# Edge count matrix of a graph layer: tiles of 20 destinations, one chunk per turn, blocks of 125 sources

## The chip, the cores and the metric

The kernel runs on one core of a Trainium2 chip. Its time is the device time of one execution in microseconds (us); less is better. A core has five engines with their own instruction streams: TensorE (PE, matrix products; PEld is its loading of weights), VectorE (DVE), ScalarE (ACT), GpSimd (POOL) and SyncE (SP, which issues DMAs). They synchronize by semaphores.

## The reference

Two layers on 3125 nodes with 256 features and 50000 edges. In each layer, a message passing part over the edges, a mixing part and experts. The change concerns the message passing of the first layer, six steps of a gated graph network:

```
for _ in range(6):
    h = jnp.maximum(node_feats @ W1.T + b1, 0.0) @ W2.T + b2
    msg = jax.ops.segment_sum(h[src], dst, num_segments=n_nodes)
    gx = msg @ W_ih.T + b_ih
    gh = node_feats @ W_hh.T + b_hh
    ...                      # gates r, z, n from gx and gh
    node_feats = (1.0 - z) * n + z * node_feats
```

The edges come sorted by destination, and the destinations are drawn as 3125 u^2, u uniform: low destinations have many edges (about 48 chunks of 125 edges meet the first 40 destinations), high ones few.

## The kernel before

The sum over edges is a product with a matrix A of counts, A[source, destination] = number of edges. It is built once, in `adjacency`, stored in DRAM as bf16 (`a_dram`, 128 sources x 25 blocks x 3200 destinations) and read again in each of the six steps by `gated_graph`.

**setup.** The edges lie in 400 chunks of 125 (one edge per partition). A source is split into its block (`src >> 7`) and its place in the block (`src & 127`). `hot_lo[e, w, c]` is 1 where the edge's place is w: the stationary operand of the count matmuls. `edge_at` is destination * 25 + block. For each tile of 40 destinations (80 tiles, `NDT`) the range of chunks that meet it is worked out on VectorE (lines 346 to 364), made even and at least four long, sent through DRAM and kept in `ranges`.

**adjacency.** Three engines walk through the same 80 tiles, in an outer loop of eight (`NM`) with ten tiles written out in its body. In a tile each engine loads the next tile's range into two registers (`fetch`, line 697) and loops over its chunks, two a visit:
- VectorE (`marks`, line 748) compares `iota_at` (1000 columns: two halves of 25 blocks x 20 destinations) with each chunk's `edge_at - tile_at`, into one of four slots of `hot_at`.
- TensorE (`visit`, line 784) multiplies each chunk's `hot_lo` with the two halves of 500 columns, into two banks; pairs of banks alternate between tiles. A tile ends with a matmul of zeros (line 809). Between the first visit and the rest it sums columns of finished tiles by a matmul with ones (line 792), which gives the degrees.
- ScalarE evicts the two banks to `a_cols` (line 831), with row sums in `edge_sum` that later tell whether a count can be too large for bf16. After five tiles SyncE stores `a_cols` (line 713) and the degrees (line 715).

The count 1032 of matmuls in the trace is 258 visits x 2 chunks x 2 halves.

**norm_transpose** normalizes the nodes and transposes them; it runs between setup and adjacency.

**gated_graph.** 42 steps (six times seven groups of 448 destinations). In each, SyncE loads five pieces of A (128 x 5 blocks x 448, line 901) into three buffers, VectorE widens them to fp32r (line 1018) into two, and TensorE multiplies them with the nodes' messages (line 950). SyncE issues a load once VectorE has widened the piece three before it.

Of the kernel before, what the change touches and what calls it, by code (L numbers as in the profile page):

```python
# [18 lines left out]
F32 = mybir.dt.float32  # L19
F32R = mybir.dt.float32r  # L20
BF16 = mybir.dt.bfloat16
# [25 lines left out]
KT = NP // 128  # L47
# [6 lines left out]
NCP = NCH + PAD  # L54
SLOTS = 4
# [4 lines left out]
NOWHERE = 1e6  # L60
STEPS = 6
# [21 lines left out]
def build(nc, A, out, debug=None):  # L83
# [28 lines left out]
    with top:  # L112
# [15 lines left out]
        deg_dram = nc.dram_tensor("deg_dram", (TC + NP,), F32).ap()  # L128
# [3 lines left out]
        range_dram = nc.dram_tensor("range_dram", (NDT, 2), I32).ap()  # L132
# [8 lines left out]
        with ExitStack() as ctx:  # L141
            nf = sb(ctx, "nf", [128, KD, NP])
            with ExitStack() as ctx_adj:
                hot_lo = sb(ctx_adj, "hot_lo", [EC, 128, NCP], BF16)
                edge_at = sb(ctx_adj, "edge_at", [EC, NCP])
                tile_at = sb(ctx_adj, "tile_at", [EC, NDT])
                iota_at = sb(ctx_adj, "iota_at", [EC, HALVES * KT * DH], F16)
                ranges = sb(ctx_adj, "ranges", [1, NDT + 1, 2], I32)
                hots = (hot_lo, edge_at, tile_at, iota_at, ranges)
                phase(setup, A, sems, sb, x_rows, ident, iota_w, src_t, rel0, base_row, rounds_t, eps_t,  # L150
                      base_dram, span_dram, chunk_dram, range_dram, hots)
                phase(norm_transpose, "n0", sems, sb, x_rows, ident, eps_t, bank, nf, False)
                phase(adjacency, sems, sb, bank, hots, a_dram, deg_dram, crowded_t, x_slots)
# [58 lines left out]
def setup(nc, A, sems, sb, x_rows, ident, iota_w, src_t, rel0, base_row, rounds_t, eps_t,  # L212
# [8 lines left out]
    with ExitStack() as ctx:  # L221
# [16 lines left out]
        src_lo_i = sb(ctx, "src_lo_i", [EC, NCH], I32)  # L238
        src_lo = sb(ctx, "src_lo", [EC, NCP], BF16)
        src_hi_i = sb(ctx, "src_hi_i", [EC, NCH], I32)  # L240
# [5 lines left out]
        meets = sb(ctx, "meets", [NDT, NCH])  # L246
        bounds_i = sb(ctx, "bounds_i", [NDT, 2], I32)
        bounds = sb(ctx, "bounds", [NDT, 2])
        tile_i = sb(ctx, "tile_i", [EC, NDT], I32)
        first = sb(ctx, "first", [NDT, 1])  # L250
        last = sb(ctx, "last", [NDT, 1])
        even = sb(ctx, "even", [NDT, 1], I32)
        range_i = sb(ctx, "range_i", [NDT, 2], I32)
        with nc.Block() as block:
# [8 lines left out]
            def _(sp):  # L263
# [16 lines left out]
                sp.dma_start(range_dram, range_i[:, :]).then_inc(range_out, 16)  # L280
                sp.wait_ge(range_out, START + 16)
                sp.dma_start(ranges[:, 0:NDT, :], range_dram.rearrange("(o t) k -> o t k", o=1)).then_inc(range_in, 16)
# [3 lines left out]
            def _(pool):  # L286
                nc.gpsimd.memset(src_lo[:, NCH:], -1.0)
                nc.gpsimd.iota(up_i[:, :], pattern=[[1, NCH]], base=1, channel_multiplier=0)
                nc.gpsimd.iota(bounds_i[:, :], pattern=[[DW, 2]], base=0, channel_multiplier=DW)
                nc.gpsimd.iota(tile_i[:, :], pattern=[[-DW * KT, NDT]], base=0, channel_multiplier=0)  # L290
                nc.gpsimd.iota(iota_i[:, :], pattern=[[1, W]], base=0, channel_multiplier=0)
                nc.gpsimd.iota(starts_i[:, :], pattern=[[W, MAXROUNDS]], base=0, channel_multiplier=0)
                nc.gpsimd.memset(ranges[:, NDT, :], 0)
# [9 lines left out]
            def _(dve):  # L303
# [8 lines left out]
                def table(part):  # L312

                    for w in range(part * 32, part * 32 + 32):
                        nc.vector.tensor_scalar(hot_lo[:, w, :], src_lo[:, :], float(w), None, ALU.is_equal)
# [10 lines left out]
                nc.vector.tensor_scalar(src_lo_i[:, :], src_t[:, :], 127, None, ALU.bitwise_and)  # L326
                then(nc.vector.tensor_scalar(src_hi_i[:, :], src_t[:, :], 7, None, ALU.arith_shift_right))
                nc.vector.tensor_copy(src_hi[:, :], src_hi_i[:, :])
                dve.wait_ge(iota_done, START + 1)
                then(nc.vector.tensor_copy(src_lo[:, 0:NCH], src_lo_i[:, :]))  # L330
# [15 lines left out]
                then(nc.vector.tensor_scalar(meets[:, :], ends_bc[:, 0, :], bounds[:, 1:2], None, ALU.is_lt))  # L346
                then(nc.vector.scalar_tensor_tensor(out=meets[:, :], in0=ends_bc[:, 1, :], scalar=bounds[:, 0:1],
                                                    in1=meets[:, :], op0=ALU.is_ge, op1=ALU.mult))
                nc.vector.tensor_tensor(up[:, :], up[:, :], meets[:, :], ALU.mult)
                then(nc.vector.tensor_tensor(down[:, :], down[:, :], meets[:, :], ALU.mult))  # L350
                nc.vector.tensor_reduce(last[:, :], up[:, :], AX, ALU.max)
                then(nc.vector.tensor_reduce(first[:, :], down[:, :], AX, ALU.max))
# [3 lines left out]
                nc.vector.tensor_copy(range_i[:, 0:1], first[:, :]).then_inc(tiles_done, 1)  # L356

                then(nc.vector.scalar_tensor_tensor(out=last[:, :], in0=last[:, :], scalar=1.0, in1=first[:, :],
                                                    op0=ALU.add, op1=ALU.subtract))
# [303 lines left out]
def adjacency(nc, sems, sb, bank, hots, a_dram, deg_dram, crowded_t, x_slots):  # L663
# [7 lines left out]
    with ExitStack() as ctx:  # L671
# [8 lines left out]
        edge_sum = sb(ctx, "edge_sum", [128, NDT * HALVES])  # L680
        bad = sb(ctx, "bad", [128, NDT * HALVES])
        bad_row = sb(ctx, "bad_row", [128, 1])
        deg = sb(ctx, "deg", [1, 2, TC])
        p_bad, p_deg = bank[7], bank[6]

        def begin(eng, tag):
# [2120 lines left out]
```

## Time and profile before

| | |
|---|---|
| median of three runs | 4265.12 us (4263.03 to 4272.1) |
| profiled execution | 4288.9 us |
| span of its profile | 4287.0 us |
| PE busy | 3770.9 us, 88% of the span, 19431 matmuls |
| DVE busy | 2588.5 us, 60% |
| ACT busy | 1499.6 us, 35% |
| POOL busy | 781.9 us, 18% |
| DMA | 302.47 MB, mean 71 GB/s |

The stages by time from the span's start: setup to 42 us, norm_transpose to 75, adjacency to 475, linear attention to about 640, gated_graph to about 2290, and then the second half of the layer and the second layer. The page's busy shares are averages over all of these. PE's share for adjacency alone is 324.1 us of the 390 from 76 to 466. Register operations, branches and waits are not counted as busy; they have rows of their own when one line of the code is asked for.

### The profile page before, as it was taken

How to read it: one execution, taken by the hardware profiler on the slowest of the kernel's cores; microseconds unless marked ns; L12 is line 12 of the kernel's file. 1: busy time of each engine (PE TensorE's matmuls, PEld its weight loads, DVE VectorE, ACT ScalarE, POOL GpSimd, SP SyncE). 2: the span in 40 equal slices, each digit the busy share in tenths (PEclk: the TensorE clock that was granted, in tenths of full speed). 3: DMA queues.
4: the chain of work that ended last, by engine and by line, in shares of the span. 5: the costliest groups of instructions: out<-in, count | busy, mean ns of one | idle time of the engine just before them, and what ended most of it. 6: DMA issues, size and time to landing. Idle time of an engine off the chain costs nothing. (4 is left out here: it accounts for less than half of the span.)

```text
span 4287.0 us, 63922 instructions
## 1 busy us (share of the span) xinstructions
PE 3770.9 (88%) x19431; PEld 3115.3 (73%) x19432; DVE 2588.5 (60%) x4981; ACT 1499.6 (35%) x3667; POOL 781.9 (18%) x611
## 2 busy tenths in 40 slices
PE   2888878999999999999996799697999999339995
PEld 1444446989989899898995688455888888338884
DVE  7766485555565555655555555545777776436665
ACT  0123221121121211211111444345887773125552
POOL 0000000000000000000000200006888883041110
PEclk9999898999999999999998899898999999569998
DMA  3123212323323233232330211003333331421112
GB/s 110 24 60 72 64 45 86 90 68 87 88 71 87 75 87 87 71 88 75 87 87 13 73 31 31 28 25 77 91 90 89 88 88 36 166 72 36 36 37 106
DMA packets 318721, 302.47 MB, mean 71 GB/s; under 512 B 108504, under 2 KB 294045, under 8 KB 317807
## 3 DMA queue, kind: packets, MB, share of 16 engines
q1 hardware_dynamic: 258437, 226.34, 18.9%
q0 software_dynamic: 56288, 65.77, 5.8%
q10 hardware_dynamic: 3722, 6.88, 0.5%
q8 instruction: 151, 2.47, 0.2%
q14 instruction: 123, 1.01, 0.1%
HBM read 244.73 MB, written 53.75 MB: 70 GB/s over the span
## 5 line engine op out<-in xcount | busy, mean ns | idle before, releaser
L950 PE MATMUL bank<-a_wide,parts 128*128 128x448 f32 x4200 | 871.8, 367 | 0.0
L950 PEld LDWEIGHTS bank<-a_wide,parts 128*128 128x128 f32 x4200 | 786.6, 188 | 76.2 <-issue 10.7
L2083 POOL DMA_INDIRECT rows<-h_dram,src_t x400 | 523.0, 1308 | 123.2 <-issue 108.6
L2199 ACT ACTIVATE hot<-eq,ea 125x80 f32<-125x80 f32 x1600 | 413.3, 350 | 0.0
L910 POOL TENSOR_TENSOR nf_g<-nf,nf_g 128x896 fp32r<-128x896 f32 x42 | 94.5, 2250 | 1623.1 <-ACT nf_g L1110 1623.1
L1018 DVE CAST a_wide<-a_cols 128x2240 fp32r<-128x2240 bf16 x210 | 274.4, 1323 | 141.2 <-PE bank L950 141.2
L959 PE MATMUL bank<-nf_g,whh 128*128 128x448 f32 x1512 | 338.5, 368 | 0.0
L959 PE MATMUL bank<-msg,wc 128*128 128x448 f32 x1512 | 337.5, 367 | 0.0
L748 DVE TENSOR_SCALAR hot_at<-iota_at,edge_at,tile_at 125x1000 f16 x516 | 256.4, 545 | 130.8 <-PE bank L784 84.2
L2125 PEld LDWEIGHTS bank<-prod,hot 125*80 125x80 f32 x2400 | 295.3, 150 | 53.7 <-issue 0.7
L2125 PE MATMUL bank<-prod,hot 125*80 125x128 f32 x2400 | 328.4, 273 | 0.0
L784 PE MATMUL bank<-hot_at,hot_lo 125*128 x1032 | 277.6, 395 | 31.2 <-DVE hot_at L748 21.7
L959 PEld LDWEIGHTS bank<-nf_g,whh 128*128 128x128 f32 x1512 | 284.1, 188 | 26.2
L959 PEld LDWEIGHTS bank<-msg,wc 128*128 128x128 f32 x1512 | 284.2, 188 | 26.0
L1115 ACT ACTIVATE msg<-bank 128x448 fp32r<-128x448 f32 x84 | 41.2, 542 | 702.9 <-PE bank L950 702.9
L2655 DVE TENSOR_TENSOR w_up<-w,w_up 128x912 fp32r<-128x912 f32 x168 | 184.8, 1101 | 126.6 <-ACT w_up L2605 126.6
L2122 PE MATMUL bank<-prod,hot 125*80 125x256 f32 x800 | 245.9, 389 | 1.3 <-DVE prod L2272 1.3
L1066 DVE TENSOR_TENSOR msg<-bank,msg 128x448 fp32r<-128x448 f32 x84 | 48.6, 620 | 308.8 <-ACT msg L1115 308.8
L784 PEld LDWEIGHTS bank<-hot_at,hot_lo 125*128 x1032 | 140.7, 149 | 120.5 <-issue 92.8
L2552 PE MATMUL bank<-w_up,x_t 128*128 128x456 f32 (+1 forms) x1008 | 223.2, 375 | 3.2 <-DVE w_up L2655 2.7
L2272 DVE TENSOR_TENSOR prod<-rows,bank 125x384 f32<-125x384 f32 x400 | 219.1, 548 | 0.0
L1646 PE MATMUL bank<-h,ew 128*128 128x448 f32 x1008 | 214.4, 367 | 1.3 <-DVE h L1783 1.3
(376 smaller groups left out, 5763.0 us busy)
## 6 DMA issues: line engine op xcount, KB each, us to landing
a_cols<-a_dram SPq DMA_DIRECT2D x210, 560.0 KB, 4.2
a_dram<-a_cols SPq DMA_DIRECT2D x16, 1250.0 KB, 7.9
w<-in_w SPq DMA_DIRECT2D x4, 2728.0 KB
deg_bc<-deg_dram SPq DMA_DIRECT2D x42, 224.0 KB, 3.2
gate_bc<-gate_dram SPq DMA_DIRECT2D x42, 224.0 KB, 3.3
x_b<-x_slots SPq DMA_DIRECT2D x56, 132.0 KB
x_slots<-no_rows SPq DMA_DIRECT2D x1, 7168.0 KB
rows<-h_dram,src_t POOLq DMA_INDIRECT x400
```

Source lines behind the costliest of these rows:

```text
L748: ins = nc.vector.tensor_scalar(slot[:, c, :], iota_at[:, :], edge_at[:, bass.ds(u + c, 1)], tile_at[:, bass.ds(t, 1)], ALU.subtract, ALU. ...
L784: ins = nc.tensor.matmul(to[h], lo, slot[:, c, h * KT * DH:(h + 1) * KT * DH], start=start and c == 0, stop=False, skip_group_check=True)
L950: ins = nc.tensor.matmul(p_msg[f][:, 0:GW], parts[:, m, c * HB + k, f * 128:(f + 1) * 128], a_wide[u % 2][:, k, :], start=(c == 0 and k == ...
L959: ins = nc.tensor.matmul(out_p[:, 0:GW], w_m[:, k, part * D + f * 128:part * D + (f + 1) * 128], x_o[:, k, :], start=(start and c == 0), s ...
L1018: nc.vector.tensor_copy(a_wide[u % 2][:, :, :], a_cols[u % 3][:, :, :]).then_inc(a_done, 1)
L1646: ins = nc.tensor.matmul(to[f][:, 0:GW], w_p[:, m, k, f * 128:(f + 1) * 128], x_p[:, i % 2, k, :], start=start and c == 0, stop=stop and c ...
L2083: nc.gpsimd.indirect_dma_start(out=rows[n % ITC][:, :], out_offset=None, in_=h_dram, in_offset=bass.IndirectOffsetOnAxis(ap=src_t[:, n:n + ...
L2122: nc.tensor.matmul(to[:, 0:4, :], hot[:, b, j, 0, :], p[:, 0:8:2, :], start=(j == 0), stop=False, skip_group_check=True)
L2125: ins = nc.tensor.matmul(to[:, 4 + c:8:3 - c, :], hot[:, b, j, 1 + c, :], p[:, 1:4 + 2 * c:2 + 2 * c, :], start=False, stop=(j == UC - 1 a ...
L2199: ins = nc.scalar.activation(hot[:, q % 2, j, m, :], eq[:, q % 2, j, :], ACT.Copy, scale=ea4[:, q * UC + j, m:m + 1])
L2272: nc.vector.tensor_tensor(slots[:, 2:8, :].rearrange("p (c a) u -> p c a u", a=2), xs1, w_cd, ALU.mult)\
L2552: ins = nc.tensor.matmul(p_h[i][:, 0:cut.stop - cut.start], x_t[x][:, n % 2, k, :], w_up[w][:, k, cut], start=(c == 0), stop=(c == len(ter ...
```

## The change

In setup the source's block is `src // 125`, made with a multiplication and a rounding constant, and its place runs from 0 to 124. `hot_lo` gets a row 125 of ones, so row 125 of every block of A counts all edges of that block to a destination. Ranges are worked out for 160 tiles of 20 destinations, at least three chunks each, without rounding to even.

In adjacency a tile is 20 destinations wide (500 columns, one bank), and four banks are used in turn. A turn is one chunk: one mark of 500 columns and one matmul. The first and the last turn of a tile are written out and have buffers of their own (`hot_first`, `hot_last`), so the matmul of zeros is gone; the turns between run in the loop with four slots (`hot_mid`). ScalarE shifts the edge table for each pair of tiles (`edge_rel`), so that a mark subtracts nothing. The degree matmuls of the loop are gone: after the last store, the rows 125 are read back from DRAM as 125 x 640, and two matmuls and a reduction give the degrees and the check on large counts. POOL's memset of `a_cols` is gone. adjacency now runs before norm_transpose. gated_graph reads and uses 125 partitions of A where it used 128.

```
+SPB = 125
+KT = -(-N // SPB)
+SPAN = 3
+NHT = NDT * HALVES
...
+                nc.gpsimd.memset(hot_lo[:, SPB + 1:, :], 0.0)
+                nc.gpsimd.memset(hot_lo[:, SPB, :], 1.0)
...
-                then(nc.vector.tensor_scalar(meets[:, :], ends_bc[:, 0, :], bounds[:, 1:2], None, ALU.is_lt))
...
+                for h in range(HALVES):
+                    ins = nc.vector.tensor_scalar(meets[:, h, :], ends_bc[:, 0, :], bounds[:, h + 1:h + 2], None, ALU.is_lt)
+                then(ins)
...
+                def marks(j, slot, u):
+                    h = j % HALVES
+                    return nc.vector.tensor_scalar(slot, iota_at[:, h * HW:(h + 1) * HW], edge_rel[:, j // HALVES % RELS, bass.ds(u, 1)],
+                                                   None, ALU.is_equal)
...
             @block.tensor
-                        for h in range(HALVES):
-                            ins = nc.tensor.matmul(to[h], lo, slot[:, c, h * KT * DH:(h + 1) * KT * DH],
-                                                   start=start and c == 0, stop=False, skip_group_check=True)
-                    ins.then_inc(used, 1)
...
-                    with pe.Fori(first + 2, past, 2) as u:
-                        visit(to, u, False)
-                    nc.tensor.matmul(to[0][:, 0:2], nil[:, :], nil[:, 0:2], start=False, stop=True,
-                                     skip_group_check=True).then_inc(acc_mm, 1)
...
+                    for j in range(2 * TH):
+                        t = g * (2 * TH) + j
+                        first, past = tile_range(pe, at, j)
+                        to = bank[j % RING][:, 0:HW]
+                        pe.wait_ge(cols_done, START + t - RING + 1)
+                        pe.wait_ge(first_done, START + t + 1)
+                        turn(to, hot_first[:, j % RING, :], first, True, False).then_inc(first_used, 1)
+                        fetch(pe, at, j + 1, t + 1)
+                        with pe.Fori(first + 1, past - 1) as u:
+                            v, slot = mid_slot(pe, turns)
+                            pe.wait_ge(mid_done, START + v + 1)
+                            turn(to, slot, u, False, False).then_inc(mid_used, 1)
+                            pe.reg_add(turns, turns, 1)
+                        pe.wait_ge(last_done, START + t + 1)
+                        turn(to, hot_last[:, j % RING, :], past - 1, False, True).then_inc(acc_mm, 1)
+                pe.wait_ge(cols_done, START + NHT)
+                pe.wait_ge(cut_done, START + 1)
+                pe.wait_ge(rows_in, START + 16)
+                for n in range(2):
+                    nc.tensor.matmul(p_deg[n][0:CUTS, 0:half], cut_sum[:, :], by_cut[:, n * half:(n + 1) * half], start=True, stop=True)\
+                      .then_inc(deg_mm, 1)
...
             @block.scalar
+                    nc.scalar.activation(edge_rel[:, b, :], edge_at[:, :], ACT.Identity, bias=tile_at[:, bass.ds(t, 1)], scale=1.0)\
+                      .then_inc(rel_done, 1)
...
             @block.sync
+                counts = a_dram[SPB:SPB + 1, :, :]
+                sp.dma_start(by_cut[:, :], counts.rearrange("o k (c n) -> (o k c) n", c=CUTS)).then_inc(rows_in, 16)
+                sp.wait_ge(deg_done, START + 2)
+                sp.dma_start(deg_dram.rearrange("(c n) -> c n", c=CUTS), deg[:, :]).then_inc(deg_out, 16)
...
 def gated_graph
-                            sp.dma_start(a_cols[u % 3][:, :, :], a_dram[:, c * HB:(c + 1) * HB, cols]).then_inc(a_in[u % 3], 16)
+                            sp.dma_start(a_cols[u % 3][0:SPB, :, :], a_dram[0:SPB, c * HB:(c + 1) * HB, cols]).then_inc(a_in[u % 3], 16)
...
-                                        p_msg[f][:, 0:GW], parts[:, m, c * HB + k, f * 128:(f + 1) * 128],
-                                        a_wide[u % 2][:, k, :], start=(c == 0 and k == 0 and m == 0),
+                                        p_msg[f][:, 0:GW], parts[0:SPB, m, c * HB + k, f * 128:(f + 1) * 128],
+                                        a_wide[u % 2][0:SPB, k, :], start=(c == 0 and k == 0 and m == 0),
```

In the program, TensorE's loop over visits stands like this before, in adjacency (L784 is `visit`, L787 the counter, L807 the loop over chunks; ISA and REGISTER_ALU are register steps, which also carry the waits):

```order
L807 ISA
L784 REGISTER_ALU
L784 ISA
L784 MATMUL bank<-hot_at,hot_lo 128x500
L784 ISA
L784 MATMUL bank<-hot_at,hot_lo 128x500
L784 ISA
L784 MATMUL bank<-hot_at,hot_lo 128x500
L784 ISA
L784 MATMUL bank<-hot_at,hot_lo 128x500
L787 ISA
L807 COMPARE_AND_BRANCH
```

The same loop after; L807 is now the matmul of a turn, L818 the loop, L822 the counter:

```order
L818 ISA
L807 REGISTER_ALU
L807 ISA
L807 MATMUL bank<-hot_mid,hot_lo 128x500
L822 ISA
L818 COMPARE_AND_BRANCH
L807 ISA
L807 MATMUL bank<-hot_last,hot_lo 128x500
```

One matmul stands where four stood, among the same register steps and branch; the step out of the loop is followed by the last turn's step and matmul.

The head of a tile on TensorE after, from the range's register step to the entry into the loop (L718 is `fetch`, L721 the range, L815 the wait for the first mark and a free bank):

```order
L721 ISA
L815 REGISTER_ALU
L807 ISA
L807 MATMUL bank<-hot_first,hot_lo 128x500
L718 ISA
L718 TENSOR_LOAD ranges
L718 ISA
L718 TENSOR_LOAD ranges
L818 ISA
L818 UNCONDITIONAL_BRANCH
```

There are 160 of these heads in place of 80. Each has the two register loads that a tile had before, and one matmul in front of them instead of four.

## Rows read from the trace of the kernel before

**Rows 1.** Timeline of PE, adjacency's first and last matmuls (start us, us, group)

```profile
83.49 1.88 PE L784 MATMUL bank<-hot_at,hot_lo 125*128 x4 [10.65 <-DVE hot_at L748]
...
463.55 0.17 PE L809 MATMUL bank<-nil 1*128 1x2 bf16 x1
```

**Rows 2.** Groups of instructions, 76 to 476 us (busy us, mean ns, idle before)

```profile
L784 PE MATMUL bank<-hot_at,hot_lo 125*128 x1032 | 277.6, 395 | 31.2 <-DVE hot_at L748 21.7 <-issue 4.8
L748 DVE TENSOR_SCALAR hot_at<-iota_at,edge_at,tile_at 125x1000 f16 x516 | 256.4, 545 | 130.8 <-PE bank L784 84.2 <-issue 43.4
L784 PEld LDWEIGHTS bank<-hot_at,hot_lo 125*128 x1032 | 140.7, 149 | 120.5 <-issue 92.8
...
L792 PE MATMUL bank<-a_cols,one_col 128*1 128x200 bf16 x425 | 49.2, 256 | 37.9 <-issue 36.2 <-ACT deg L837 1.7
```

**Rows 3.** Timeline of weight loads inside a long tile

```profile
117.50 0.63 PEld L784 LDWEIGHTS bank<-hot_at,hot_lo 125*128 x4 [0.53 <-issue]
118.67 0.64 PEld L784 LDWEIGHTS bank<-hot_at,hot_lo 125*128 x4 [0.54 <-issue]
```

**Rows 4.** Sequencer's instructions of lines 807 and 697 (ns min/median/max, first and last start)

```profile
L807 PEldq COMPARE_BRANCH x178: 67/207/218, 87.2 to 462.5; - x178
...
L697 PEldq TENSOR_LOAD <-ranges x162: 295/301/1106, 80.7 to 461.1; - x162
```

**Rows 5.** Timeline of PE, ends of five sparse tiles, first and last

```profile
369.64 0.17 PE L809 MATMUL bank<-nil 1*128 1x2 bf16 x1
...
381.59 0.17 PE L809 MATMUL bank<-nil 1*128 1x2 bf16 x1
```

**Rows 6.** Line 697 in 307 to 312 us; engines' windows (clock, DMA share, GB/s last)

```profile
L697 PEldq TENSOR_LOAD <-ranges x2: 930/941/952, 308.3 to 309.4; - x2
...
308.00:309.00 1.00, 0.81 (x4) 0.30 (x3) 0.99 (x2) 1.00 (x3) 0.00 (x0) 1.00 1.00 270
```

**Rows 7.** Timeline of DVE at adjacency's start

```profile
76.56 7.33 DVE L748 TENSOR_SCALAR hot_at<-iota_at,edge_at,tile_at 125x1000 f16 x8 [4.21 <-issue]
```

**Rows 8.** Timeline of DVE in setup, ranges of the tiles

```profile
23.19 0.42 DVE L346 TENSOR_SCALAR meets<-ends_bc,bounds 80x400 f32<-80x400 f32 x1 [0.38 <-DMA ends_bc<-chunk_hi_dram]
23.65 0.63 DVE L347 SCALAR_TENSOR_TENSOR meets<-ends_bc,bounds,meets 80x400 f32<-80x400 f32 x1
```

**Rows 9.** Timeline: ranges through DRAM in setup; adjacency's last store, next stage's start

```profile
28.02 0.31 SPq L280 DMA_DIRECT2D range_dram<-range_i  x1
30.89 0.21 SPq L282 DMA_DIRECT2D ranges<-range_dram  x1
...
465.27 0.55 SPq L713 DMA_DIRECT2D a_dram<-a_cols  x1
...
475.32 0.31 POOL L499 MEMSET vb<- 128x256 f32 x1 [394.85 <-POOLq L96]
```

**Rows 10.** Weight loads of lines 950 and 2102 (ns min/median/max, first and last start)

```profile
L950 PEld LDWEIGHTS bank<-a_wide,parts x4200: 185/188/191, 699.1 to 2285.8; 128*128 128x128 f32 x191
...
L2102 PEld LDWEIGHTS bank<-ea,fw x100: 180/182/283, 2936.4 to 3566.8; 24*128 24x128 f32 x100
```

**Rows 11.** Windows: one load of a_cols; the 125-row load of line 2059; page's issues

```profile
1024.00:1027.00 3.00, 3.00 (x16) 2.76 (x16) 0.00 (x0) 0.00 (x0) 0.00 (x0) 1.00 0.64 194
2930.00:2932.00 2.00, 0.00 (x0) 0.00 (x0) 0.00 (x0) 0.00 (x0) 2.00 (x1) 0.50 0.32 117
...
a_cols<-a_dram SPq DMA_DIRECT2D x210, 560.0 KB, 4.2
```

**Rows 12.** Timeline of gated_graph: casts of A's pieces (DVE) and their loads (SP)

```profile
787.30 1.33 DVE L1018 CAST a_wide<-a_cols 128x2240 fp32r<-128x2240 bf16 x1 [2.96 <-PE bank L950]
803.98 1.60 SPq L901 DMA_DIRECT2D a_cols<-a_dram  x2
818.11 1.33 DVE L1018 CAST a_wide<-a_cols 128x2240 fp32r<-128x2240 bf16 x1 [0.34 <-PE bank L950]
822.34 1.33 DVE L1018 CAST a_wide<-a_cols 128x2240 fp32r<-128x2240 bf16 x1 [2.90 <-PE bank L950]
```

More of the change, by code:

```diff
@@ L60 @@
 NOWHERE = 1e6
+ROUNDER = 1.5 * 2 ** 23
 STEPS = 6
@@ L312, in table @@
                 def table(part):
-                    for w in range(part * 32, part * 32 + 32):
+                    for w in range(part * 32, min(part * 32 + 32, SPB)):
                         nc.vector.tensor_scalar(hot_lo[:, w, :], src_lo[:, :], float(w), None, ALU.is_equal)
@@ L351, in _ @@
-                nc.vector.tensor_reduce(last[:, :], up[:, :], AX, ALU.max)
-                then(nc.vector.tensor_reduce(first[:, :], down[:, :], AX, ALU.max))
+                for h in range(HALVES):
+                    ins = nc.vector.tensor_scalar(meets[:, h, :], ends_bc[:, 0, :], bounds[:, h + 1:h + 2], None, ALU.is_lt)
+                then(ins)
+                for h in range(HALVES):
+                    ins = nc.vector.scalar_tensor_tensor(out=meets[:, h, :], in0=ends_bc[:, 1, :], scalar=bounds[:, h:h + 1],
+                                                         in1=meets[:, h, :], op0=ALU.is_ge, op1=ALU.mult)
@@ L354, in _ @@
+                then(ins)
+                for h in range(HALVES):
+                    nc.vector.tensor_tensor(up_met[:, h, :], up[:, :], meets[:, h, :], ALU.mult)
+                    ins = nc.vector.tensor_tensor(down_met[:, h, :], down[:, :], meets[:, h, :], ALU.mult)
+                then(ins)
+                nc.vector.tensor_reduce(last[:, :], up_met[:, :, :], AX, ALU.max)
+                then(nc.vector.tensor_reduce(first[:, :], down_met[:, :, :], AX, ALU.max))
                 then(nc.vector.tensor_scalar(first[:, :], first[:, :], -1.0, float(NCH), ALU.mult, ALU.add))
@@ L355, in _ @@
                 then(nc.vector.tensor_scalar(first[:, :], first[:, :], float(NCH - 1), None, ALU.min))
-                nc.vector.tensor_copy(range_i[:, 0:1], first[:, :]).then_inc(tiles_done, 1)
-                then(nc.vector.scalar_tensor_tensor(out=last[:, :], in0=last[:, :], scalar=1.0, in1=first[:, :],
-                                                    op0=ALU.add, op1=ALU.subtract))
-                then(nc.vector.tensor_scalar(last[:, :], last[:, :], float(PAD), None, ALU.max))
-                then(nc.vector.tensor_copy(even[:, :], last[:, :]))
@@ L365, in _ @@
+                nc.vector.tensor_tensor(range_i[:, :, 1], first[:, :], last[:, :], ALU.add).then_inc(tiles_done, 1)
                 table(2)
@@ L738, in _ @@
             @block.vector
             def _(dve):
[L740 to L751 removed]
+                at, turns = begin(dve, "dve")
@@ L761, in _ @@
-                dve.wait_ge(cols_done, START + NDT * HALVES)
-                nc.vector.tensor_scalar(bad[:, :], edge_sum[:, :], float(EXACT), None, ALU.is_ge).then_inc(bad_done, 1)
+                        with dve.Fori(first + 1, past - 1) as u:
+                            v, slot = mid_slot(dve, turns)
+                            dve.wait_ge(mid_used, START + v - (SLOTS - 1))
+                            marks(j, slot, u).then_inc(mid_done, 1)
+                            dve.reg_add(turns, turns, 1)
@@ L811, in _, with turn @@
-                with pe.Fori(0, NM) as g:
-                    for j in range(2 * TT):
-                        counts(g, g * (2 * TT) + j, j)
-                pe.wait_ge(cols_done, START + NDT * HALVES)
-                pe.wait_ge(deg_done, START + NM * 2)
-                degrees(1, 0, 1).then_inc(deg_mm, 1)
+                at, turns = begin(pe, "pe")
+                def turn(to, slot, u, start, stop):
+                    return nc.tensor.matmul(to, hot_lo[:, :, bass.ds(u, 1)].rearrange("p w o -> p (w o)"), slot, start=start, stop=stop,
+                                            skip_group_check=True)
```

253 lines of the change are left out of this document (115 added, 138 removed).

## The prediction

> **What bounds the kernel now.** I read the windows by stage first, to see how much of the span this change can touch, and then the groups of instructions of the stage that counts edges. That stage runs from about 75 to 475 us. TensorE starts its first count matmul at 83.49 and its last at 463.55 [rows 1]: 380.1 us of a profiled span of 4287.0. The rest of the kernel reads the matrix that it leaves, but is not rewritten.
>
> In this stage TensorE issues 1032 matmuls of 500 columns and VectorE writes 516 marks of 1000 columns [rows 2]. 516 is 258 visits of two chunks each. I counted the same 516 from the reference's sorted destinations, which makes the list of the tiles' ranges trustworthy. VectorE waits 84.2 us of it for TensorE to give a slot back, TensorE only 21.7 us for VectorE, so VectorE is not the pace. But TensorE's array is not either: its weight loads stand idle 92.8 us for "issue", that is for nothing but their own instruction stream [rows 2]. Inside a long tile this shows plainly: four loads in 0.63 us, 0.53 us of nothing, four loads again, and a new visit every 1.17 us [rows 3]. So the pace is TensorE's sequencer: register arithmetic, the wait, the loop's branch. Its branch alone takes 207 ns in the median (67 when it falls through), and each tile fetches its range with two register loads of 0.30 us during which the queue gets nothing new [rows 4].
>
> In the sparse tiles (two visits each) five tiles end between 369.64 and 381.59: (381.59 - 369.64)/4 = 2.99 us a tile [rows 5]. As a test of the two prices: 80 x 2.99 + 98 x 1.17, for the 98 visits beyond two a tile, is 354 us; the other 26 of the 380 are stores' slow register loads (below), seven turns of the outer loop and a slow start. The stage is explained to a few per cent by issue prices alone.
>
> **What a turn costs.** A visit issues four matmuls; after the change a turn issues one. Four loads start within 0.63 - 0.15 = 0.48 us (the group's length less one load, [rows 2, 3]), so 1.17 - 0.48 = 0.69 us of a visit is machinery: counter, compare and branch, register step, wait, address. The changed loop has the same machinery, row for row (first fences of the section on the change), around one matmul instead of four. A turn in the loop therefore costs 0.68 to 0.75 us; I take 0.71. The bounds: not under 0.55 (one branch of 207 ns and four register steps), not over 0.85.
>
> The Trainium skill's page "Advanced Engine Details and Errata", section "Control Flow Timing", gives a compare-and-branch about 108 ns; the trace has 207 ns for the taken one [rows 4]. By the page a turn would be about 0.61 us and the sum 13 us smaller; the trace decides.
>
> A tile of 20 destinations keeps what a tile of 40 had: the two register loads, the entry into the loop and the way out. From 2.99 us I take off three further matmul issues in each of two visits (2 x 0.41 to 0.48) and one semaphore wait of its own (0.10), and add the last turn outside the loop (0.15): 2.1 to 2.3 us. I take 2.28, the upper end, since the four-load burst overlaps its register steps with full queues. Bounds 2.0 and 2.7.
>
> **The sum for the stage.** From the same inputs: 160 tiles of 20 destinations, each at least three turns, 608 turns in all (33 in the first tile; 118 tiles have the least, three). Three turns are inside the price of a tile, so 608 - 480 = 128 further loop turns remain.
> - Tiles: 160 x 2.28 = 365 us.
> - Further turns: 128 x 0.71 = 91 us.
> - Outer loop, seven turns of about 0.5: 4 us.
> - Slow register loads. While a store of a_cols runs, its DMA engines are busy (share 1.00), and a load of the range takes 0.94 us instead of 0.30 [rows 4, 6]. That is 16 stores before and after, but tiles are shorter, so more loads fall into each: I take three per store instead of two, 15 x 3 x 0.64 = 29 us, plus 2 us at the start while x_slots is filled.
> Together 491 us where 380 stood: +111 us. The 85 us fewer of array work (608 matmuls for 1032) and the 425 degree matmuls (49.2 us busy, [rows 2]) buy nothing, since the sequencer that feeds them does not get shorter. VectorE's half-size marks (at most its 545 ns of now) hide: its loop has the same kind of machinery, and it runs up to four slots ahead. ScalarE has one eviction and half a 125x404 activation per tile, well under 1.5 us beside 2.28. Four banks in place of two pairs relax waits that cost TensorE little: 21.7 us in all and mostly at the start.
>
> **Around the stage.**
> - Start: the first mark lay 4.18 us under POOL's memset of a_cols (8 marks in 7.33 us, [rows 7]) and TensorE waited for that memset; both are gone. ScalarE must make the first shifted edge table instead. -5 us.
> - Setup: VectorE's chain on the ranges now does two halves: one more of 0.42 and one of 0.63 [rows 8], two more products and twice the length in two reductions, five small operations fewer; the sources' blocks take two more operations, the tables three fewer. +3 us, -0 to +5.
> - Tail: now the last store is issued at 465.27, the phase over at 475.32 [rows 9]. After it, one row of the matrix must come back from DRAM, then a reduction or matmul, a copy, and a DMA of the degrees. A small round from DRAM takes 30.89 - 28.02 = 2.9 us [rows 9]; two of them and 1.5 us of compute follow the store's landing, and one DMA of 2 us that ran beside it is gone: +8 us (5 to 12).
> - norm_transpose only changes its place.
> Sum: 111 - 5 + 3 + 8 = +117 us. Against the profiled execution, 4288.9 us (4287.0 of span and 1.9 around it), 4406; the median of the runs is 4265.12, 24 us lower, and I carry the difference over: 4382 us.
>
> **Message stage.** gated_graph now uses 125 rows of weights, not 128. A load of 24 rows takes 182 ns where 128 rows take 188 [rows 10], so 4200 loads gain at most 4200 x 0.15 ns, under 1 us. Its loads of a_cols are the risk. One takes 3 x 0.64 = 1.92 us of all 16 DMA engines [rows 11]. A load over 125 partitions later in this kernel holds the share at 0.32, five engines of 16 [rows 11]. On five engines one load takes 1.92 x 16/5 = 6.1 us. The two issued at 803.98 must be there for the casts at 818.11 and 822.34 [rows 12]: with 4.2 - 1.9 = 2.3 us of latency (4.2 us from issue to landing now, [rows 11]) they land at 812.4 and 818.5. Hidden, with 4 us to spare; cost 0.
>
> The Trainium skill, "DMA: Bandwidth & Descriptors", section on why a DMA increments its semaphore by 16, says the hardware picks the largest number up to 16 that divides the slowest dimension of both patterns: 16 for 128, 5 for 125. The share of 0.32 agrees. Were it wrong, the load would stay at 2 us; the sum is the same.
>
> **The rivals.**
> - A, faster: the array sets the pace and "issue" is only queueing. For it: in a long tile TensorE is shown busy nearly without a break. Each matmul then costs 1.17/4 = 0.29 us: 608 x 0.29 = 176 against 1032 x 0.29 = 299, -123, and the degree matmuls' gaps -25; with +6 around the stage, 4123 us. Against it: 0.53 us without a load in every visit, and VectorE and TensorE both at rest in the same tiles. It decides where a tile with its share of further turns falls under 380/160 = 2.4 us; I have 2.9. Chance 0.05.
> - B, much slower: the loads of a_cols on five engines are late. A step of the message stage takes 822.34 - 787.30 = 35.0 us (the cast of the same chunk, one step on, [rows 12]) and needs five of them. For it: one DMA over fewer engines. At 8.5 us each, five take 42.5; 42 steps x 7.5 = +315, 4700 us. It decides from about 8 us a load, against 6.1. Chance 0.04.
> - C, slower still in the stage: register loads are slow not only under stores but throughout, since both engines fetch twice as often: 320 x 0.64 less the 31 counted = +175, 4557 us. Against it: they take 0.30 in the median now, though both engines fetch. Chance 0.03.
> - D: the machinery overlaps more when a turn has one matmul (tile 1.6, turn 0.5): 160 x 1.6 + 64 + 33 = 353, no change to within 0.2% with the rest: 4250 to 4275. Chance 0.03.
>
> **How the numbers follow.** The forecast, slower by 117 us, has 0.85. Its own bounds: tile 2.0 to 2.7 and turn 0.55 to 0.85 give 423 to 574 us for the stage, but both ends together are unlikely; half of each side gives -35 and +45, with the tail and setup: 4335 to 4435. What is left out is about 0.1 below and 0.1 above. A difference of 0.2% (8.5 us) is about what a measurement tells. Faster 0.05, the same 0.03, slower 0.92.
>
> **What would show it.** In the profile after: matmuls of the stage 608, their stretch about 490 us; the count matmuls' weight loads idle for "issue" far more than busy; starts of neighbouring loop turns 0.71 us apart in the first tile and tiles 2.3 us apart at the end; VectorE waiting for TensorE, not the reverse; the granted clock may fall to its lower level (1.2 GHz) in the sparse part with no effect, as a matmul there (1.88 us for four in rows 1) still fits into a turn. gated_graph's casts wait for TensorE, never for a DMA, and its DMA share is more even. The forecast is wrong if turns come closer than 0.55 us, or if casts wait for loads.

## The result, and the profile after

The changed kernel takes 4350.42 us (median of four runs, 4348.09 to 4353.55), the kernel before 4266.26 us on the same chip: a ratio of 1.0196, 95% interval 1.0179 to 1.0214. It is 84 us slower; 117 us were forecast, with a range of 4335 to 4435 us.

The two profiled spans, 4346.5 and 4287.0 us, differ by only 59.5 us. About 24 us of the rest belong to the profile of before alone, in a stage far behind the change. Here are the first and last weight load of the edge convolution, in the profile of before and in that of after (instructions of one line: ns min/median/max, first and last start in us):

```profile
L2125 PEld LDWEIGHTS bank<-prod,hot x2400: 147/150/253, 2946.5 to 3584.7; 125*80 125x80 f32 x185
```

```profile
L2139 PEld LDWEIGHTS bank<-prod,hot x2400: 147/150/258, 3030.5 to 3644.7; 125*80 125x80 f32 x185
```

The stretch is 638.2 us in the first and 614.2 in the second, with the same code, and about 615 in every later run. So the profile of before had one slow stage that its median run does not have; in it a gather of GpSimd took 1308 ns in the mean, after the change 1236. The prediction was right to carry the difference between profile and median over. Whoever reads the change as the difference of the two spans gets 24 us too little.

The counting stage after, against [rows 1, 2] (timeline of TensorE's first and last matmul; then the groups of 40 to 520 us: busy us, mean ns, idle before):

```profile
46.99 0.63 PE L807 MATMUL bank<-hot_first,hot_lo 125*128 125x500 bf16 x1 [46.99 <-DVE hot_first L769]
...
509.52 0.62 PE L807 MATMUL bank<-hot_last,hot_lo 125*128 125x500 bf16 x1
```

```profile
L807 PE MATMUL bank<-hot_mid,hot_lo 125*128 x288 | 183.5, 637 | 143.9 <-issue 104.8 <-DVE hot_mid L769 27.3
L769 DVE TENSOR_SCALAR hot_mid<-iota_at,edge_rel 125x500 f16 x288 | 101.0, 351 | 244.8 <-PE bank L807 196.5 <-issue 48.3
...
L807 PEld LDWEIGHTS bank<-hot_mid,hot_lo 125*128 x288 | 42.0, 146 | 308.3 <-issue 308.3
L807 PEld LDWEIGHTS bank<-hot_first,hot_lo 125*128 x160 | 23.3, 146 | 78.3 <-issue 78.3
L807 PEld LDWEIGHTS bank<-hot_last,hot_lo 125*128 x160 | 23.3, 146 | 34.1 <-issue 34.1
```

The stage lasts 509.52 - 46.99 = 462.5 us where it lasted 380.1. 288 + 160 + 160 = 608 matmuls stand there. Their weight loads are busy 89 us and idle 421 us, 47 of which lie before the first of them; the other 374 us of the stage are idle for "issue": nothing but TensorE's own instruction stream stands in front of them. VectorE waits 196.5 us for TensorE in the loop's marks (84.2 before).

Neighbouring turns in the first tile, and neighbouring tiles in the sparse part (timeline of weight loads; compare [rows 3, 5]):

```profile
54.08 0.14 PEld L807 LDWEIGHTS bank<-hot_mid,hot_lo 125*128 x1 [0.57 <-issue]
54.84 0.14 PEld L807 LDWEIGHTS bank<-hot_mid,hot_lo 125*128 x1 [0.61 <-issue]
55.56 0.15 PEld L807 LDWEIGHTS bank<-hot_mid,hot_lo 125*128 x1 [0.57 <-issue]
...
57.76 0.14 PEld L807 LDWEIGHTS bank<-hot_mid,hot_lo 125*128 x1 [0.57 <-issue]
...
380.12 0.14 PEld L807 LDWEIGHTS bank<-hot_first,hot_lo 125*128 x1 [0.18 <-issue]
381.55 0.15 PEld L807 LDWEIGHTS bank<-hot_mid,hot_lo 125*128 x1 [1.28 <-issue]
381.91 0.14 PEld L807 LDWEIGHTS bank<-hot_last,hot_lo 125*128 x1 [0.22 <-issue]
382.23 0.14 PEld L807 LDWEIGHTS bank<-hot_first,hot_lo 125*128 x1 [0.17 <-issue]
```

A turn is (57.76 - 54.08)/5 = 0.74 us, a sparse tile 382.23 - 380.12 = 2.11 us. In the tile one gap stands out: 1.28 us between the first and the middle turn, where the two register loads are.

Around the stage, on both sides of it (timeline after; compare [rows 7, 9]):

```profile
42.31 0.14 DVE L389 CAST rounds_t<-widest 1x1 int32<-1x1 f32 x1
44.20 0.17 POOL L751 IOTA no_id_i<- 128x56 int32 x1 [38.62 <-POOLq L102]
...
510.92 0.54 SPq L738 DMA_DIRECT2D a_dram<-a_cols  x1
518.38 0.31 SPq L742 DMA_DIRECT2D by_cut<-a_dram  x1
521.76 0.82 DVE L791 TENSOR_REDUCE worst<-by_cut 125x1 f32<-125x640 bf16 x1 [19.27 <-DMA by_cut<-a_dram]
523.18 0.27 SPq L744 DMA_DIRECT2D deg_dram<-deg  x1
526.88 12.26 DVE L412 BATCH_NORM_STATS2 stat<-x_rows  x25 [3.48 <-PEq L102]
...
555.19 0.31 POOL L512 MEMSET vb<- 128x256 f32 x1 [509.21 <-POOLq L102]
```

linear attention begins at 555.19 where it began at 475.32: 79.9 us later. 82.4 of them are the stage; the rest, -2.5 us, is made of start, setup, tail and norm_transpose, and is taken apart below. The message stage that follows adds 3.3 us: the weight loads of line 964 run from 779.2 to 2369.2 us, those of line 950 ran from 699.1 to 2285.8 [rows 10].

### The profile page after: what moved, and what is told of

The parts are those of the page before. It is cut to its first block and busy times, and to the rows that moved or that the text cites. A ratio compares the mean times of both kernels' runs of the same rounds, so it can differ in the third digit from the quotient of the medians.

```text
span 4346.5 us, 63373 instructions
## 1 busy us (share of the span) xinstructions
PE 3751.6 (86%) x18503; PEld 3017.5 (69%) x18504; DVE 2525.1 (58%) x5074; ACT 1539.5 (35%) x3577; POOL 751.4 (17%) x612
## 3 DMA queue, kind: packets, MB, share of 16 engines
q8 instruction: 151, 2.47, 0.2%
## 5 line engine op out<-in xcount | busy, mean ns | idle before, releaser
L964 PE MATMUL bank<-a_wide,parts 125*128 125x448 f32 x4200 | 872.5, 367 | 0.2 <-DVE a_wide L1032 0.2
L964 PEld LDWEIGHTS bank<-a_wide,parts 125*128 125x128 f32 x4200 | 785.7, 188 | 78.4 <-issue 10.2
L2097 POOL DMA_INDIRECT rows<-h_dram,src_t x400 | 494.3, 1236 | 124.1 <-DVE prod L2286 77.0
L1032 DVE CAST a_wide<-a_cols 125x2240 fp32r<-125x2240 bf16 x210 | 274.2, 1323 | 141.6 <-PE bank L964 141.5
L807 PE MATMUL bank<-hot_mid,hot_lo 125*128 x288 | 183.5, 637 | 143.9 <-issue 104.8
L807 PEld LDWEIGHTS bank<-hot_mid,hot_lo 125*128 x288 | 42.0, 146 | 308.3 <-issue 308.3
L769 DVE TENSOR_SCALAR hot_mid<-iota_at,edge_rel 125x500 f16 x288 | 101.0, 351 | 244.8 <-PE bank L807 196.5
```

The costliest lines, as they stand in the source:

```text
L807: return nc.tensor.matmul(to, hot_lo[:, :, bass.ds(u, 1)].rearrange("p w o -> p (w o)"), slot, start=start, stop=stop, skip_group_check=True)
L964: ins = nc.tensor.matmul(p_msg[f][:, 0:GW], parts[0:SPB, m, c * HB + k, f * 128:(f + 1) * 128], a_wide[u % 2][0:SPB, k, :], start=(c == 0 ...
L1032: nc.vector.tensor_copy(a_wide[u % 2][0:SPB, :, :], a_cols[u % 3][0:SPB, :, :]).then_inc(a_done, 1)
L2097: nc.gpsimd.indirect_dma_start(out=rows[n % ITC][:, :], out_offset=None, in_=h_dram, in_offset=bass.IndirectOffsetOnAxis(ap=src_t[:, n:n + ...
```

## The experiments

All times are medians, with the ratio to the kernel before on the same chip. Two theories run through them. **S**: the instruction stream of TensorE (its sequencer) sets the pace of the counting stage. **A**: the array, or VectorE's marks, set it.

**e3, half of the columns.** In all turns but the first of a tile, mark and matmul have 250 columns. The kernel leaves out half of the counts of these chunks. One line of the edit:

```
-turn(to, slot, u, False, False)
+turn(to[:, 0:HW // 2], slot[:, 0:HW // 2], u, False, False)
```

> The changed kernel with 250 instead of 500 columns in the marks and matmuls of all turns but the first of each tile (448 of 608), so half of the counts of these chunks is left out. Theory (sequencer): no change, 4350 us (4345 to 4354). Rival A (the array or the marks of VectorE set the pace of a turn): at least 0.1 us a turn less for the array (250 columns at 2.4 GHz), 448 x 0.10 = 45 us less, 4305 us; up to half of 0.72 us a turn, 4190 us.

Measured 4351.58 us (changed kernel 4350.42). The matmuls of the loop's turns fell from 637 to 429 ns and their marks from 351 to 290. The stage still took 508.80 - 46.84 = 462.0 us, since the idle time before the matmuls grew (143.9 to 192.8 us for those of the loop):

```profile
L807 PE MATMUL bank<-hot_mid,hot_lo 125*128 x288 | 123.6, 429 | 192.8 <-issue 150.1 <-DVE hot_mid L769 42.7
```

Theory A, rival A of the prediction, is out. The trap here is "PE busy nearly without a break" in a long tile: an array that is shown busy is no bound if it gets less work and the stage's time does not change.

**e1 and e2, wide tiles again, with two chunks or one in a turn.** e1 puts the old tiling back (80 tiles of 40, visits of two chunks) and leaves blocks of 125, the row of ones and the read-back. e2 is e1 with one chunk a visit.

```
 e1 to e2:
-                    for c in range(2):
+                    for c in range(1):
...
-                        with pe.Fori(first + 2, past, 2) as u:
+                        with pe.Fori(first + 1, past) as u:
```

> The changed kernel with the old tiling put back: 80 tiles of 40 destinations, visits of two chunks and four matmuls, ranges even and at least four, one edge table. Blocks of 125 sources, the row of ones, the read-back for the degrees and the order of the phases stay changed. Theory (TensorE's sequencer sets the pace of the counting stage, and the loss is all in its 160 tile heads and its turns of one matmul): the stage returns from 463 us to 376 to 380, so 4350 - 85 = 4265 us (4258 to 4272). Rival (a part of the loss sits in the blocks of 125: read-back, loads over 125 partitions, setup): 10 to 30 us of the 84 stay, 4276 to 4296 us.

Measured 4259.81 us, ratio 0.9986 (0.9977 to 0.9996). The stage runs from 44.95 to 418.81, 373.9 us. All of the loss is gone, and 6.6 us more, so the rival (blocks of 125, read-back and setup hold a part of the loss) fails. Sparse tiles still cost what they did before (the last two ends are 418.81 - 415.81 = 3.00 us apart), though the degree matmuls between them are gone: those cost the stage nothing there.

> As the kernel with the old tiling put back, but with one chunk (two matmuls) in a turn of the loop, ranges not made even, 481 turns in 80 tiles. It separates one chunk per turn from narrow tiles. Theory (every turn pays 0.57 us of register steps and branch plus 0.15 us for each matmul that it issues): a tile of two turns 2.34 us x 80 = 187, the 321 further turns x 0.87 = 279, stores' slow loads and the outer loop 27: 493 us for the stage, slower even than the changed kernel: 4380 us (4360 to 4400). Rival (the tile heads, doubled by the narrow tiles, are the loss; turns hide behind the array): about the old stage, 4265 to 4290 us.

Measured 4374.11 us, ratio 1.0251; the stage runs from 44.61 to 535.89, 491.3 us (493 expected). The loop of e2 (weight loads of the first tile):

```profile
60.35 0.27 PEld L812 LDWEIGHTS bank<-hot_at,hot_lo 125*128 x2 [0.61 <-issue]
61.19 0.27 PEld L812 LDWEIGHTS bank<-hot_at,hot_lo 125*128 x2 [0.57 <-issue]
62.07 0.27 PEld L812 LDWEIGHTS bank<-hot_at,hot_lo 125*128 x2 [0.61 <-issue]
```

(62.07 - 60.35)/2 = 0.86 us a turn: 0.74 us with one matmul, 0.12 for the second. Tiles of 40 with one chunk a turn are slower than tiles of 20, so it is not narrow tiles alone that cost.

**e9, narrow tiles with visits of two chunks**, the fourth corner. Its `visit` against that of e1:

```
-                        to = [bank[(j % 2) * HALVES + h][:, 0:KT * DH] for h in range(HALVES)]
+                        to = bank[j % RING][:, 0:HW]
...
-                        for h in range(HALVES):
-                            ins = nc.tensor.matmul(to[h], lo, slot[:, c, h * KT * DH:(h + 1) * KT * DH],
+                        ins = nc.tensor.matmul(to, lo, slot[:, c, :],
```

> The changed kernel's 160 tiles of 20 destinations and its four banks, but visits of two chunks as before (two matmuls of 500 columns, spans even and at least four, one matmul of zeros to end a tile): 370 visits, 50 of them beyond two a tile. It is the fourth corner beside wide tiles with visits (e1), wide tiles with turns (e2) and the changed kernel. Theory (sequencer): a tile 2.34 us x 160 = 374, 50 x 0.87 = 44, slow loads and outer loop 35: 453 us for the stage, 4339 us in all (4325 to 4350). Rival (narrow tiles are cheap by themselves, the loss is only that a loop turn carries one chunk): near e1, 4260 to 4290 us.

Measured 4364.45 us, 25 more than expected and outside the expected range; the stage is 522.65 - 48.09 = 474.6 us. The timeline of TensorE shows why (ends of two sparse tiles):

```profile
381.26 0.18 PE L830 MATMUL bank<-nil 1*128 1x2 bf16 x1
...
383.73 0.18 PE L830 MATMUL bank<-nil 1*128 1x2 bf16 x1
```

A tile costs 2.47 us, not 2.34: against 2.99 before, four matmuls less save 0.52 us, 0.13 each. 160 x 2.47 + 50 x 0.87 = 439, with the 35 for loads and loops 474. The theory stands, and the rival (4260 to 4290 us) is out; the saving per matmul was taken too high. The four corners of the stage, in us:

| | two chunks a turn | one chunk a turn |
|---|---|---|
| tiles of 40 | 373.9 (e1) | 491.3 (e2) |
| tiles of 20 | 474.6 (e9) | 462.5 (the change) |

Either half of the change costs about 100 to 117 us by itself. Together they cost 89, since with one chunk a turn a narrow tile's minimum is three matmuls, where visits of two chunks force four: 2.11 us against 2.47.

**e4, one register load for both ends of a tile's range.**

```
-            for k in range(2):
-                eng.reg_load(at[j % 2][k], ranges[0:1, bass.ds(t, 1), k:k + 1].rearrange("p a b -> p (a b)"))
+            eng.reg_load(at[j % 2], ranges[0:1, bass.ds(t, 1), :].rearrange("p a b -> p (a b)"))
```

> The changed kernel, but each engine fetches both ends of a tile's range with one register load into two registers, where it had two loads. Theory (the loads block the sequencer for 0.30 us each, with 0.10 us of register step): 160 x 0.40 = 64 us less, and half of the 26 us that the slow loads under the stores add on TensorE: 13 us less; 4350 - 77 = 4273 us (4262 to 4290). Rival A (array or VectorE sets the pace, the loads lie beside it): under 5 us less, 4346 us. Rival: a load into two registers takes as long as two: no change, 4350 us.

Measured 4314.76 us: 36 us less, not 77. The load into two registers is nearly as long as two loads (sequencer's instructions; in the changed kernel the median of TensorE's is 298 ns, 322 of them):

```profile
L717 PEldq TENSOR_LOAD <-ranges x161: 530/547/1857, 45.5 to 475.0; - x161
```

What goes is only the register step and the gaps between the two: the stage is 476.48 - 46.93 = 429.6 us, 33 shorter, 0.21 us a tile, where 0.40 was expected. Here a load is paid by its registers, not only by its instruction. Rival A's "under 5 us" fails as it did in e3.

**e7 and e10, what the model asks for.** e7 is e1 with a table that holds only each tile's first chunk. The loop of a tile runs to the first chunk of the next tile, which is loaded anyhow; chunks and destinations are both sorted, so a tile's last chunk is never beyond that. Setup then needs no ends, no minimum and no evenness.

```
-            for k in range(2):
-                eng.reg_load(at[j % 2][k], ranges[0:1, bass.ds(t, 1), k:k + 1].rearrange("p a b -> p (a b)"))
+            eng.reg_load(at[j % 2], ranges[0:1, bass.ds(t, 1), :].rearrange("p a b -> p (a b)"))
...
-                        with pe.Fori(first + 2, past, 2) as u:
+                        with pe.Fori(first + 2, tile_range(pe, at, j + 1) + 1, 2) as u:
```

> The kernel of e1 (old tiling, blocks of 125) with one register load per tile in place of two: only the first chunk of a tile is kept in the table, and the loop of a tile runs to the first chunk of the next one, which is then already in a register; so setup no longer works out the ends, the least span and the evenness (some 10 operations of VectorE less). Theory (TensorE's sequencer sets the pace, a load with its register step costs it 0.40 us): 80 x 0.40 = 32 us less, 5 to 9 us less of slow loads, 3 to 5 us less of setup: 4260 - 42 = 4218 us (4210 to 4230), faster than both kernels. Rival (VectorE, whose marks of 1000 columns take 516 x 0.545 = 281 us, takes over at once): at most 10 to 15 us less, 4246 us.

Measured 4214.93 us (4210.89 to 4217.27), ratio 0.9880 (0.9861 to 0.9898): faster than both kernels. The stage is 375.03 - 40.37 = 334.7 us, 39 less than in e1, and begins 4.6 us sooner. Sparse tiles end 2.62 us apart (timeline):

```profile
316.57 0.17 PE L797 MATMUL bank<-nil 1*128 1x2 bf16 x1
...
319.19 0.17 PE L797 MATMUL bank<-nil 1*128 1x2 bf16 x1
```

that is 0.37 less than before, near the 0.40 of a load with its register step. The groups of e7 show how far this road goes:

```profile
L783 PE MATMUL bank<-hot_at,hot_lo 125*128 x1032 | 277.0, 391 | 90.7 <-DVE hot_at L744 77.2 <-issue 4.4
L744 DVE TENSOR_SCALAR hot_at<-iota_at,edge_at,tile_at 125x1000 f16 x516 | 255.1, 537 | 79.8 <-PE bank L783 51.9 <-issue 24.6
```

Of the 77.2 us for which TensorE waits for VectorE, 40.4 lie before the stage's first matmul, so 37 are left. Before, it was 21.7 with 10.7 ahead of the first, so 11. VectorE waits 51.9 for TensorE (84.2 before). The two have come closer; the expectation of e10 below takes the 77 us as they stand.

e10 is e7 with one load into two registers for two tiles:

> As e7 (old tiling, blocks of 125, only the first chunk of each tile kept), with one register load into two registers for two tiles. In e4 such a load took 547 ns, where one into one register takes 298. Theory (sequencer of TensorE sets the pace): per two tiles 2 x 0.40 becomes 0.65, 40 x 0.15 = 6 us less, 4209 us (4203 to 4214). Rival (in e7 TensorE already waits 77 us for VectorE's marks, so VectorE is the pace now and the loads lie beside it or count there in part): no change, 4213 to 4216 us.

Measured 4209.28 us (4207.67 to 4211.31), ratio 0.9866 (0.985 to 0.9883): the stage 371.19 - 41.41 = 329.8 us, 4.9 less than in e7, where the price of e4 gives 6. The two medians are 5.7 us apart and their runs overlap by 0.4 us, so that this last step is small but likely, not certain.

**e6, loads of a_cols over 128 partitions again.**

```
-a_cols[u % 3][0:SPB, :, :], a_dram[0:SPB, c * HB:(c + 1) * HB, cols]
+a_cols[u % 3][:, :, :], a_dram[:, c * HB:(c + 1) * HB, cols]
```

> The changed kernel with gated_graph's loads of a_cols over all 128 partitions again; matmuls and casts stay on 125. Theory (the loads over 125 partitions are hidden, as predicted): no change, 4350 us (4345 to 4354), though the loads take about 2 us of 16 engines instead of about 6 of 5. Rival B' (they cost the 3 us by which the message stage grew, 1586.7 to 1590.0 us): 3 us less, 4347 us, and the stage is back at 1587 us.

Measured 4349.32 us. The message stage stays at 1590.0 us. The narrower loads cost nothing, and the 3 us are not theirs.

**e5 and e8, where a loop lies in the code.** In the profile after, norm_transpose is 4.2 us shorter than before, though not a line of it changed: its loop of 25 turns shows as one row of 12.26 us (above), and its first and last start lie 11.8 us apart, 17.0 before. e5 puts norm_transpose back ahead of adjacency; e8 leaves the kernel before as it was and pads VectorE's code ahead of that loop.

```
 e8:
-                with dve.Fori(0, NT) as t:
+                with nc.Fori(0, NT, engines=OrderedEngineSet([dve.engine]), head_slot={dve.engine: 0} if tag == "n0" else None) as t:
```

> The changed kernel with norm_transpose put back between setup and adjacency, nothing else. In the trace after, the 25 turns of its loop over BATCH_NORM_STATS2 take 11.8 us, before 17.0 us, with the same instructions. Theory P (the place of that loop in VectorE's code makes its turns slow or fast, not the data or the neighbours): the loop is at another place again, any of the two; if it is 17.0, the kernel takes 5 us more, 4355 us, if 11.8, 4350 us. Rival (running before adjacency, while nothing else runs, or the memory layout makes it slow): 17.0 us for certain, 4355 us. The counting stage itself stays at 463 us in both.

> The kernel before, with the first norm_transpose's loop over BATCH_NORM_STATS2 started at a fixed slot of VectorE's code (padding ahead of it, jumped over); the loop's instructions stay the same. Theory P (place in the code): 25 turns in 11.8 us instead of 17.0, the kernel 5 us faster, 4261 us. Rival (neighbours or memory layout): still 17.0 us, 4266 us.

e5 took 4354.37 us, and its loop is slow as before; e8 took 4261.3 us, ratio 0.9987 (0.9977 to 0.9996), 3.2 us less than before where 5 were expected, and its loop is fast. Timeline of VectorE in e5, then in e8:

```profile
47.63 0.43 DVE L413 BATCH_NORM_STATS2 stat<-x_rows  x1 [0.28 <-issue]
48.34 0.43 DVE L413 BATCH_NORM_STATS2 stat<-x_rows  x1 [0.28 <-issue]
```

```profile
43.50 12.24 DVE L400 BATCH_NORM_STATS2 stat<-x_rows  x25 [2.47 <-PEq L97]
```

One turn takes 0.71 or 0.49 us, with the same instructions of the same durations; only gaps between them differ. Since e8 changes nothing but the place, the place is the cause. The Trainium skill's page "Advanced Engine Details and Errata", section "ISA Cache", speaks of cache lines of 256 instructions, of which an engine holds two; a loop that lies across a line's end would fit with it, but no run here shows where the line's end is.

e5 seems to give a second answer by chance, and it does not. Its counting stage shows a granted clock of 0.50 (the lower level, 1.2 GHz) from end to end, that of the changed kernel 1.00 (2.4 GHz). The windows of the stage, in e5 and then in the changed kernel (us, busy of PE, PEld, DVE, ACT, POOL; clock, DMA share, GB/s):

```profile
80.00:543.00 463.00, 317.76 (x607) 88.46 (x607) 199.77 (x608) 134.49 (x239) 0.00 (x0) 0.50 0.28 58
```

```profile
47.00:510.00 463.00, 318.35 (x608) 88.52 (x608) 203.06 (x608) 135.62 (x241) 0.00 (x0) 1.00 0.27 57
```

The same 463 us, but also the same TensorE busy time: a matmul of the loop took 637 ns in both. What a level does to these instructions can be seen inside e9, which has two matmuls of 500 columns in a visit (timeline of PE, first visit, a visit of the first tile, a sparse one; then windows around the last two):

```profile
48.09 1.05 PE L816 MATMUL bank<-hot_at,hot_lo 125*128 x2 [48.09 <-DVE hot_at L777]
...
58.10 0.65 PE L816 MATMUL bank<-hot_at,hot_lo 125*128 x2 [0.23 <-issue]
...
380.27 1.05 PE L816 MATMUL bank<-hot_at,hot_lo 125*128 x2 [0.34 <-DVE hot_at L777]
```

```profile
57.00:63.00 6.00, 4.32 (x14) 2.05 (x14) 5.56 (x16) 0.00 (x0) 0.00 (x0) 1.00 1.09 343
376.00:388.00 12.00, 10.40 (x25) 2.98 (x25) 7.30 (x20) 2.94 (x5) 0.00 (x0) 0.50 0.00 1
```

Two matmuls take 0.65 us at 1.00 and 1.05 us at 0.50. The first of a pair takes 0.43 us at the higher level, as in the visits of before, and 0.64 at the lower, and all 608 of the changed kernel took 0.62 to 0.65. So its array ran at the lower rate too. Its trace holds no clock record before 546 us, as that of e9 holds none before 55.2, and such a stretch reads 1.00. The two stages are the same measurement twice, and e5 says nothing against the array. What refutes it is e3. The trace of e2 has a weaker test of the same kind, since it records both levels in one stage: neighbouring turns of two matmuls, from branch to branch, took 0.86 us in the median at 1.00 (198 turns) and 0.88 at 0.50 (116), while such a pair takes 0.65 and 1.05.

## Why the prediction was right, and where it was off

**The mechanism holds**: the sequencer's steps set the stage's pace, and fewer matmuls in more turns make it longer (e3, e4, the four corners). The direction is right and the time lies in the range; the sum is 33 us too large. Term by term, forecast and measured:

| term | forecast, us | measured, us |
|---|---|---|
| 160 tiles | 160 x 2.28 = 365 | 160 x 2.11 = 338 |
| 128 further turns | 128 x 0.71 = 91 | 128 x 0.74 = 95 |
| slow loads, outer loop | 35 | 462.5 - 433 = 30 |
| the stage, less before | +111 | +82.4 |
| start | -5 | -5.8 (44.20 to 46.99, 2.8 us; before 74.92 to 83.49, 8.6) |
| setup | +3 | +1.9 (its last cast at 42.31, before at 40.39) |
| tail | +8 | +5.3 (509.52 to 526.55, 17.0; before 463.55 to 475.32, 11.8) |
| norm_transpose | 0 | -4.2 (526.55 to 555.19, 28.6; before 42.12 to 74.92, 32.8) |
| message stage | 0 | +3.3 |

The measured terms add up to 83 of the 84 us.

- **The price of a tile** is the mis-sized term: 27 of the 33 us. The prediction calls its subtraction 2.1 to 2.3 us, but its own terms, 2.99 - (0.82 to 0.96) - 0.10 + 0.15, give 2.08 to 2.22. It took 2.28, above all of that, "since the four-load burst overlaps its register steps with full queues". The trace after gives 2.11, and the sequencer's records show no such overlap. In the sparse tile of before that starts at 372.5, the steps of four matmuls begin at 374.43, 374.57, 374.73 and 374.89, and the next step at 375.01: 0.59 us, where the one matmul of a turn after the change has 0.16 (381.43 to 381.59). The first visit has 0.60 against 0.12. Six matmuls less save 0.91 us, within the 0.82 to 0.96 taken off, and the last turn adds 0.12. With these, 2.99 - 0.91 - 0.10 + 0.12 = 2.10. A tile of 2.15, the middle of the range worked out again, would have given 4361 us.
- **The price of a turn** (0.68 to 0.75, 0.71 taken) is met by 0.74; with a second matmul it is 0.86.
- **Slow register loads under the stores** came out within a few us. What is left over is 30 us, where 35 were taken with the outer loop. The trace has the loads themselves: 51 of TensorE's 322 took over 0.4 us, together 27 us more than at the median of 298 ns; before it was 31 of 162 and 20 us. A kernel with other stores was not tried.
- **Tail**: from the request for the row of counts to the end it is 526.55 - 518.38 = 8.2 us, the forecast 8 (round 3.4, compute 1.4, degrees out 3.4). But the old tail had about 2.6 us of its own after its store had landed (the landing of that store is not in the trace; with the 7.46 us of the last store after, it is 465.27 + 7.46 = 472.73, and the next stage begins at 475.32). So only 5.3 us are new.
- **norm_transpose "only changes its place"** was the step that failed in kind: here the change of place was worth 4.2 us. Its loop's turns went from 0.71 to 0.49 us, as they also do when only the place changes (e8). That this and the message stage's 3.3 us, both put at nothing, nearly cancel in the sum is luck.
- **gated_graph**: the loads on five engines are hidden, as forecast (e6), with a share near a third while such a load runs. One window of 4 us reads

```profile
1104.00:1108.00 4.00, 4.00 (x22) 3.68 (x21) 0.00 (x0) 0.00 (x0) 0.00 (x0) 1.00 0.34 118
```

The casts wait 141.5 us for TensorE, as before, and for no DMA. The stage is still 3.3 us longer, 0.2% of 1587. TensorE is busy through all of it in both, and the kernels with blocks of 125 range from 1588.2 to 1590.7 us, the two with blocks of 128 (before, e8) stand at 1586.7 and 1586.8. The cause stays open.
- **The rivals**: A is refuted by e3. B would need casts that wait for loads. C would need slow loads throughout; their median is 298 ns. D needed turns of 0.5 us and tiles of 1.6. Its own sum is off: 353 against 380 for the stage and +6 around it give 4244 us, not 4250 to 4275.

## What to carry to other kernels

If weight loads are idle for "issue" as here, suspect that the loop is paid by the turn and by the tile, not by the column, and test it with fewer columns (e3). Then count the branch, the wait, the register steps and the register loads, and put more matmuls between them. Here four matmuls in a visit of 1.17 us beat one in a turn of 0.74 us. The gain of e7, 50 us against before, came mostly from taking out a register load per tile: 45 us against e1, of which 39 in the stage and 5 ahead of it, where setup is shorter. Check a granted clock against the length of an instruction that occurs at both levels before drawing on it. When a step changes its place in the program, look at the turns of its short loops before and after; and compare the profile of before, stage by stage, with later profiles before trusting a difference of spans.

## What the runs showed of the hardware

- A register load takes 0.30 us of the sequencer into one register and 0.55 us into two (e4), so joining two loads saves only the step between them.
- One more matmul costs TensorE's sequencer 0.12 to 0.13 us in e2 and e9 and 0.14 to 0.16 in the visits of four of before; a whole further turn costs 0.74 us.
- A loop of VectorE took 0.49 or 0.71 us a turn by its place in the code alone (e8, e5).
- A matmul of 500 columns that follows a pause took 0.43 us at the higher level of the clock and 0.64 at the lower (before, e9). All 608 of the changed kernel took 0.62 to 0.65, though its windows read 1.00: a stretch ahead of the first clock record reads so whatever the array did.
- A mark of 250 columns took 290 ns, one of 500 columns 351 (e3, after); a straight line through the two leaves 0.23 us at no columns. With the subtraction in it, 500 columns took 407 ns (e9) and 1000 took 537 (e7).
